# Sixteen-head attention: row maxima subtracted through spare contraction rows instead of one-hot products

### What is the reference?

```python
def _L0_xattn_ref(q, k, v, Wq, bq, Wk, bk, Wv, bv, Wo, bo):   # 16 heads of 8
    qh, kh, vh = proj(q, Wq, bq), proj(k, Wk, bk), proj(v, Wv, bv)
    scores = jnp.einsum('bhqd,bhkd->bhqk', qh, kh) / jnp.sqrt(8)
    attn = jax.nn.softmax(scores, axis=-1)
    out = jnp.einsum('bhqk,bhkd->bhqd', attn, vh)
    return out.transpose(0, 2, 1, 3).reshape(bs, -1, 128) @ Wo.T + bo
...
x = x + jnp.tanh(g_xattn[0]) * _L0_xattn_ref(_layernorm(x), ctx_1024, ctx_1024, ...)
x = x + jnp.tanh(g_ffn[0]) * _L0_ffn_ref(_layernorm(x), ...)       # 16 experts
x = x + jnp.tanh(g_xattn[1]) * _L1_xattn_ref(...)                  # one head
x = x + jnp.tanh(g_ffn[1]) * _L1_ffn_ref(...)                      # quantised
x = x + jnp.tanh(g_xattn[2]) * _L2_xattn_ref(...)                  # 16 heads, as in L0
x = x + jnp.tanh(g_ffn[2]) * _L2_ffn_ref(...)
x = x + jnp.tanh(g_xattn[3]) * _L3_xattn_ref(...)
x = x + jnp.tanh(g_ffn[3]) * _L3_ffn_ref(...)
```

### What was edited?

The two zero contraction rows of each head are used. On the key side ScalarE writes ones into them once per buffer. On the query side they are zero for the first score product, and SP then writes the negated maxima, in two bf16 parts, into them for each batch, with two transfers of 128 packets of 256 bytes. The one-hot products go. A step (TURN_LAG) is added between turning the maxima and the shifted scores, so the later stages are one step later; the schedules of the neighbouring stages shift by one with it. At the start, the step before the first scores is merged into the next. SP sends keys, zeros and queries at fixed steps between the maxima.

```diff
+    NEG_SLOTS = (6, 7)
+    READS = 16 * (2 * len(Q_PARTS) + len(NEG_SLOTS))
-    S_LAG, NEG_LAG, E_LAG, PV_LAG, T_LAG, OUT_LAG = 6, 7, 8, 9, 10, 11
+    S_LAG, NEG_LAG, TURN_LAG, E_LAG, PV_LAG, T_LAG, OUT_LAG = 6, 7, 8, 9, 10, 11, 12
...
-    def clear_parts(self, pool, i):
-        pool.memset(self.parts_t[i][:].bitcast(F32), 0.0).then_inc(self.parts_clear[i], 1)
-    def clear_parts_scalar(self, act, i):
...
+    def mark_slots(self, act, i):
+        rows = self.parts_t[i][:, 1].bitcast(F32)
+        act.activation(rows, self.g["pick"].unsqueeze(2).to_broadcast([128, self.PAIRS, GT // 2]), ACT.Copy)\
+           .then_inc(self.parts_clear[i], 1)
...
+    def send_zeros(self, sp, n):
+        for slot in self.NEG_SLOTS:
+            sp.dma_start(self.parts_t[n % 3][slot:128:8, 0], self.g["zero_rows"][:].unsqueeze(1).to_broadcast([16, self.PAIRS, GT]))\
+              .then_inc(self.part_in[n % 3], 16)
+    def neg_sent(self, eng, n):
+        if n >= 0:
+            eng.wait_ge(self.neg_in[n % 3], 16 * len(self.NEG_SLOTS) * (n // 3 + 1))
+    def send_maxima(self, sp, n):
+        at = T * (n % GB)
+        sp.wait_ge(self.neg_taken, n + 1)
+        for slot in self.NEG_SLOTS:
+            sp.dma_start(self.parts_t[n // GB % 3][slot:128:8, 0, :, at:at + T],
+                         self.negmax_t[n % self.BUFS][slot:128:8].unsqueeze(1).to_broadcast([16, self.PAIRS, T]))\
+              .then_inc(self.neg_in[n % 3], 16)
     def sync(self, sp, between=None):
-        for n in range(GROUPS):
...
+        for n in range(2):
+            self.send_keys(sp, n)
             if between is not None:
                 between(n)
+            self.send_zeros(sp, n)
+            self.send_queries(sp, n, range(3))
+            self.context(sp, n + 2)
+        for s in range(self.TURN_LAG, B + self.TURN_LAG):
+            self.send_maxima(sp, s - self.TURN_LAG)
+            n = s // GB
+            if s % GB == 0 and 2 < n <= GROUPS:
+                self.send_queries(sp, n - 1, range(1, 3))
+                if n + 1 < GROUPS:
+                    self.context(sp, n + 1)
+            if s % GB == 2 and n < GROUPS:
+                self.send_keys(sp, n)
+            if s % GB == 3 and n < GROUPS:
+                self.send_zeros(sp, n)
+                self.send_queries(sp, n, range(1))
...
-            pool.tensor_tensor(neg[:, :, 0:8], self.zeros[:], m[:], ALU.subtract).then_inc(self.neg_step, 1)
...
+            pool.tensor_tensor(neg[:, :, 6:64:8], self.zeros[:], m[:], ALU.subtract).then_inc(self.neg_step, 1)
+            pool.wait_ge(self.neg_step, 2 * n + 1)
+            pool.tensor_tensor(r[:], m[:], neg[:, :, 6:64:8], ALU.add).then_inc(self.neg_step, 1)
+            pool.wait_ge(self.neg_step, 2 * n + 2)
+            pool.tensor_tensor(neg[:, :, 7:64:8], self.zeros[:], r[:], ALU.subtract).then_inc(self.negmax_ready, 1)
...
         def shifted(n, half):
             if half == 0:
-                pe.wait_ge(self.neg_taken, n + 1)
+                self.neg_sent(pe, n)
             reach(pe, self.probs_ready, 2 * n + half)
             for j in range(4):
-                p = 4 * half + j
                 for a in range(2):
-                    lo = 64 * a
-                    pe.matmul(self.ps_e[:, a, j], pt[lo:lo + 64, 1, p, T * j4:T * j4 + T],
-                              pt[lo:lo + 64, 0, p, T * j4:T * j4 + T], start=True, stop=False)
-                for a in range(2):
-                    lo = 64 * a
-                    last = pe.matmul(self.ps_e[:, a, j], pick[lo:lo + 64, p], neg[lo:lo + 64], start=False, stop=True)
+                    lo, p = 64 * a, 4 * half + j
+                    last = pe.matmul(self.ps_e[:, a, j], pt[lo:lo + 64, 1, p, T * j4:T * j4 + T],
+                                     pt[lo:lo + 64, 0, p, T * j4:T * j4 + T], start=True, stop=True)
...
-        n = self.group(s, 2, self.Y_LAG)
+        n = self.group(s, 3, self.Y_LAG)
...
-        n = self.group(s, 3, self.V_LAG)
+        n = self.group(s, 2, self.V_LAG)
...
-                a0.clear_parts_scalar(act, 1)
+                a0.mark_slots(act, 1)
...
-                pool.tensor_copy(pick[:], w["pick"].unsqueeze(2).to_broadcast([128, 8, 128])).then_inc(pick_made, 1)
...
-                    a.tensor(pe, s)
+                    if s != 5:
+                        a.tensor(pe, s, 5 if s == 6 else None)
```

More of the change, by code:

```diff
@@ L151, in __init__ @@
         self.negmax = [sb(f"negmax{i}", [T, 2, 64], BF16) for i in range(self.BUFS)]
-        self.negmax_t = [sb(f"negmax_t{i}", [128, T], BF16) for i in range(2)]
+        self.negmax_t = [sb(f"negmax_t{i}", [128, T], BF16) for i in range(self.BUFS)]
         self.probs = [sb(f"probs{i}", [T, 2, 4, T]) for i in range(2)]
@@ L167, in __init__ @@
         self.v_made, self.v_ready = sem("v_made"), sem("v_ready")
+        self.neg_in = [sem(f"neg_in{i}") for i in range(3)]
         self.parts_clear = [sem(f"parts_clear{i}") for i in range(3)]
@@ L228, in context, with spread @@
           .then_inc(self.ctx_in[n % 3], 16)
-    def spread(self, sp, n, side, parts, order, made):
-        for part in range(3):
+    def spread(self, sp, n, side, parts, order, made, which=range(3)):
+        for part in which:
             sp.wait_ge(made[part], n + 1)
@@ L239, in parts_sent, with send_keys @@
             eng.wait_ge(self.part_in[n % 3], self.READS * (n // 3 + 1))
-    def sync(self, sp, between=None):
-        for n in range(GROUPS):
[L243 to L246, removed]
+    def send_keys(self, sp, n):
+        if n < 3:
+            sp.wait_ge(self.parts_clear[n], 1)
+        reach(sp, self.e_ready, 8 * (n - 2))
+        self.spread(sp, n, 1, self.k_parts[n % 2], self.K_PARTS, (self.k_high, self.k_step, self.k_cut))
@@ new lines, in send_zeros, with send_queries @@
+    def send_zeros(self, sp, n):
+        for slot in self.NEG_SLOTS:
+            sp.dma_start(self.parts_t[n % 3][slot:128:8, 0], self.g["zero_rows"][:].unsqueeze(1).to_broadcast([16, self.PAIRS, GT]))\
+              .then_inc(self.part_in[n % 3], 16)
+    def send_queries(self, sp, n, parts):
+        self.spread(sp, n, 0, self.q_parts[n % 2], self.Q_PARTS, (self.q_high, self.q_step, self.q_cut), parts)
+    def neg_sent(self, eng, n):
+        if n >= 0:
+            eng.wait_ge(self.neg_in[n % 3], 16 * len(self.NEG_SLOTS) * (n // 3 + 1))
@@ L295, in gpsimd, with vector @@
             self.normalise(pool, n, slice(2, GB))
-    def vector(self, dve, s):
+    def vector(self, dve, s, q_step=None):
         def row_maxima(n, half):
@@ L325, in vector @@
                                      ALU.add, ALU.subtract).then_inc(self.k_rest, 1)
-        n = self.group(s, 1)
+        n = self.group(s if q_step is None else q_step, 1)
         if n is not None:
@@ L350, in scalar @@
             act.activation(self.out_h[n % 2][:], self.ps_o[:, 0:2], ACT.Copy).then_inc(self.out_h_ready, 1)
-        n = self.batch(s, self.E_LAG)
+        n = self.batch(s, self.TURN_LAG)
         if n is not None:
             act.wait_ge(self.neg_turned, n + 1)
-            reach(act, self.e_ready, 2 * n - 2)
-            act.activation(self.negmax_t[n % 2][:], self.ps_neg, ACT.Copy).then_inc(self.neg_taken, 1)
+            self.neg_sent(act, n - self.BUFS)
+            act.activation(self.negmax_t[n % self.BUFS][:], self.ps_neg, ACT.Copy).then_inc(self.neg_taken, 1)
         n = self.batch(s, self.PV_LAG)
@@ L390, in scalar, with tensor @@
                            ACT.Copy).then_inc(self.v_ready, 1)
-    def tensor(self, pe, s):
+    def tensor(self, pe, s, q_step=None):
         g, w = self.g, self.w
@@ L409, in shifted @@
             j4 = n % GB
[L410 removed]
+            pt = self.parts_t[n // GB % 3]
             if half == 0:
[L412 removed]
+                self.neg_sent(pe, n)
             reach(pe, self.probs_ready, 2 * n + half)
             for j in range(4):
[L415 removed]
                 for a in range(2):
[L417 to L422 removed]
+                    lo, p = 64 * a, 4 * half + j
+                    last = pe.matmul(self.ps_e[:, a, j], pt[lo:lo + 64, 1, p, T * j4:T * j4 + T],
+                                     pt[lo:lo + 64, 0, p, T * j4:T * j4 + T], start=True, stop=True)
             last.then_inc(self.e_ready, 1)
@@ L435, in values @@
             last.then_inc(self.pv_done, 1)
-        n = self.batch(s, self.E_LAG)
+        n = self.batch(s, self.TURN_LAG)
         if n is not None:
             pe.wait_ge(self.negmax_ready, n + 1)
-            reach(pe, self.out_n_ready, n - 2)
+            reach(pe, self.out_n_ready, n - 3)
             reach(pe, self.neg_taken, n)
@@ L452, in tensor @@
             pe.wait_ge(self.out_h_ready, n + 1)
-            pe.wait_ge(self.neg_taken, min(n + 3, B))
+            pe.wait_ge(self.neg_taken, min(n + 4, B))
             reach(pe, self.out_n_ready, n)
@@ L717, in expert_tensor @@
             last.then_inc(self.down_done, 1)
```

(85 more changed lines are left out.)

8 lines of the change are left out of this document (removed).

### What does the profiler show before the change?

One profiled execution on the slowest core, in us unless ns is written; L12 is line 12 of the kernel. 1 busy time (PEld: TensorE's weight loads), 2 busy tenths in 40 slices (PEclk: granted clock), 3 DMA queues, 4 the chain that ended last, 5 costly groups with the idle time before them and its releaser, 6 DMA issues. The chain is left out here.

```text
span 838.5 us, 20816 instructions
## 1 busy us (share of the span) xinstructions
PE 708.2 (84%) x7954; PEld 488.7 (58%) x7954; DVE 565.4 (67%) x1436; ACT 408.0 (49%) x733; POOL 392.6 (47%) x884
## 2 busy tenths in 40 slices
PE   2489899998999999999798557258999999688884
PEld 1256676775666666666587214136767676476663
DVE  3688777865677766656378688436787786557673
ACT  3266677764222232221465228255767776445551
POOL 7587555753004001010563104856656746558863
PEclk9999999999999999999999658568999999979997
DMA  4645433104444224460110000153333320001011
GB/s 134 176 136 183 133 91 100 55 3 103 103 102 99 68 42 100 102 127 2 35 42 1 0 0 2 34 141 103 102 91 93 100 79 3 14 13 51 26 39 38
DMA packets 63170, 60.13 MB, mean 72 GB/s; under 512 B 4496, under 2 KB 54368, under 8 KB 62816
## 3 DMA queue, kind: packets, MB, share of 16 engines
q1 hardware_dynamic: 62352, 54.85, 25.7%
q10 hardware_dynamic: 720, 3.95, 1.3%
HBM read 31.26 MB, written 2.36 MB: 40 GB/s over the span
## 5 line engine op out<-in xcount | busy, mean ns | idle before, releaser
L82 POOL TENSOR_SCALAR n_eps_var<-n_mv 128x4 f32<-128x4 f32 (+1 forms) x30 | 11.8, 393 | 197.7 <-DVE n_mv L73 183.5
L662 ACT ACTIVATE m_silu<-ps_s 128x512 f32<-128x512 f32 x64 | 38.2, 597 | 117.4 <-PE ps_e L700 115.9
L302 DVE TENSOR_REDUCE a_rowmax<-a_ps_s 128x8 f32<-128x1024 f32 x64 | 78.2, 1222 | 21.0 <-PE a_ps_s L404 19.5
L302 DVE TENSOR_REDUCE a_rowmax<-ps_s 128x8 f32<-128x1024 f32 x64 | 78.1, 1220 | 20.7 <-PE ps_s L404 19.6
L623 DVE TENSOR_TENSOR m_prod<-m_silu,ps_e 128x512 f32<-128x512 f32 x64 | 43.8, 684 | 52.2 <-ACT m_silu L662 52.2
L344 ACT ACTIVATE a_probs<-a_ps_e 128x1024 f32<-128x1024 f32 x64 | 65.6, 1025 | 26.5 <-PE a_ps_e L422 23.1
L344 ACT ACTIVATE a_probs<-ps_e 128x1024 f32<-128x1024 f32 x64 | 65.6, 1025 | 26.3 <-PE ps_e L422 23.0
L699 PE MATMUL ps_s<-m_xs,wp 128*128 128x512 f32 x128 | 67.1, 607 | 0.0
L700 PE MATMUL ps_e<-m_xs,wp 128*128 128x512 f32 x128 | 65.9, 596 | 0.0
L275 POOL TENSOR_TENSOR a_negmax<-a_zeros,a_rowmax 128x16 bf16<-128x16 f32 x64 | 14.3, 223 | 83.2 <-DVE a_rowmax L302 83.2
L628 DVE TENSOR_TENSOR m_hid<-m_prod,a_parts_t 128x512 f32<-128x512 f32 x64 | 44.3, 693 | 7.0
(11 more groups left out here) (385 smaller groups left out, 1903.7 us busy)
## 6 DMA issues: line engine op xcount, KB each, us to landing
a_parts_t<-a_k_parts SPq DMA_DIRECT2D x96, 128.0 KB, 2.5
a_parts_t<-a_q_parts SPq DMA_DIRECT2D x96, 128.0 KB, 2.6
a_parts_t<-combine SPq DMA_DIRECT2D x16, 768.0 KB, 10.0
a_ctx_b<-ctx_t SPq DMA_DIRECT2D x16, 256.0 KB, 3.2
a_parts_t<-combine SPq DMA_DIRECT2D x16, 256.0 KB, 3.9
x<-x_in SPq DMA_DIRECT2D x8, 256.0 KB, 4.1
a_cs<-ctx_t SPq DMA_DIRECT2D x8, 256.0 KB, 2.8
t_cs<-ctx_t SPq DMA_DIRECT2D x8, 256.0 KB, 3.0
```

The costliest lines, as they stand in the source:

```text
L302: dve.tensor_reduce(self.rowmax[n % self.BUFS][:, :, 4 * half:4 * half + 4], self.ps_s, AX.X, ALU.max).then_inc(self.max_ready, 1)
L662: act.activation(self.silu[k % 2][:], self.ps_g[k % 2], ACT.Silu).then_inc(self.silu_ready, 1)
```

### What were the times without the change?

| | |
|---|---|
| median of 3 runs | 843.68 us (838.99 to 843.86) |
| profiled execution | 840.28 us, span 838.5 us |
| TensorE busy | 708.2 us (84%) |
| VectorE busy | 565.4 us (67%) |
| ScalarE busy | 408.0 us (49%) |
| GpSimd busy | 392.6 us (47%) |
| mean DMA rate | 72 GB/s |
| mean granted TensorE clock | 0.937 |

### What happened to the run time?

Slower: a run takes 0.96% more time than it did.

| | before | after |
|---|---|---|
| median | 842.23 us (4 runs) | 850.15 us (4 runs, 846.67 to 850.97) |
| ratio | | 1.0096, 95% interval 1.0066 to 1.0126 |
| profiled execution, span | 840.28 us, 838.5 us | 846.67 us, 844.9 us |
| TensorE busy | 708.2 us | 690.8 us |
| GpSimd busy | 392.6 us | 364.8 us |

A forecast was written before the change was run, and what follows sets the result against it. TensorE's order of work was taken to bound, VectorE close behind. Saving 16 us in groups and perhaps 2 us in fills, less 2 to 3 us in each attention, gave net 12 to 14 us off: 829 us, between 816 and 843.

The forecast's parts named there:

- the time of a pair of maxima: In the attentions, about 6 us from ScalarE's copy to use, against 4 to 6 us for issue, backlog and landing.
- SP's load: SP issues 23 transfers a group instead of 13, 0.63 to 0.73 us each: 14.5 to 16.8 us of 17.6 us.
- The strongest way to the other side: SP's backlog sets the attention group at 19.6 us, 16 groups add 14 us, kernel 856 us; slower was given 0.11.
- The removed products: In attention, 1.9 us a group off TensorE, of which 1.15 us counts in some 14 undisturbed groups: 16 us.
- Its own sum for VectorE: VectorE's 15.0 us an attention group, about 28 instructions with an estimated 0.1 us between neighbours, put near 17.3 us.
- The added step: One more pipeline step in each of two attentions costs 2 to 3 us each in fill and drain.
- ScalarE's smaller fills: ScalarE's fills of the parts become half as large, saving perhaps 2 us.

### Why was the prediction wrong?

The main cause: the change puts transfers between ScalarE's copy of the maxima and TensorE's next product, and too many of them come late, for two reasons that cost about the same. SP, the only queue that issues them, is nearly full; and large weight loads in flight during the first attention delay their landing. With one transfer instead of two for the same rows the kernel went from 850.15 us (ratio to before 1.0096) to 841.18 us (1.000, 0.997 to 1.003); with the expert weights loaded in 24 thin pieces besides, to 831.15 us (0.9888, 0.9843 to 0.9933). By the ratios the first is worth 8 us and the second 9 us. Both cures together make the kernel 1.1% faster than before, where the forecast was 1.7% (829 against 843.68 us). Thin loads in the kernel before changed nothing (ratio 1.0002).

- The step that failed: the time of a pair of maxima. The prediction gave a pair about 6 us from ScalarE's copy to its use, put issue, backlog and landing at 4 to 6 us, and said "It should just fit". The middle was right, a median of 4.3 to 4.4 us from the copy's end to the landing, but the spread was left out: 16 of 64 pairs took over 6 us, up to 10.6 us. For the slowest pair SP started 2.4 us after it was ready, and the transfers took 7.5 us to land instead of 1.9 us; TensorE waited 5.06 us.
- SP's load. The prediction counted 23 issues a group at 0.63 to 0.73 us, 14.5 to 16.8 us in order. That was right: from 600 to 690 us an issue took 0.73 us, 16.7 us a group. What it did not draw from this is that in so full a queue one slip passes to the next: SP waited for 6.4 us of 90 only, and a pair of maxima in an ordinary group started 2.65 us after it was ready. The strongest way to the other side was priced as a group of 19.6 us and 856 us in all. Most groups of the second attention kept at 18.1 to 18.7 us, so the mechanism was named but its shape was wrong: it took the gain away in the steady part and cost real time only in disturbed groups.
- What else uses the DMA engines. In the first attention ScalarE's queue loads 3.5 MB of weights in three pieces, and with the largest in flight the group took 27.0 us instead of 18.8. The prediction left this out and counted that attention's groups as undisturbed. It was the first attention that lost: 201.2 us against 193.3. With the loads moved behind the last keys this group took 17.80 us, and a wait of 2.51 us appeared beside the new place. With the thin loads no pair took longer than 4.7 us from issue to landing.
- TensorE's clock in the first attention. The mean granted clock from 20 to 160 us was 1.00 before and 0.90 after. TensorE stood still from 83.43 to 88.49 us, and from 86 to 93 us it was granted 0.51, near the lower level of 1.2 GHz; eight small products took 0.61 us there and 0.40 us elsewhere. With both cures the clock was back at 1.00, so a part of what they gain may be clock; it was not measured apart. In the kernel before with thin loads it was 0.95 over the same window without a loss of time.
- The removed products. The prediction took 1.9 us a group off TensorE and expected VectorE and the shared score bank to leave 1.15 us of it, a group of 17.6 us. Its own sum for VectorE, 15.0 us and 28 times 0.1 us, makes 17.8 and not 17.3 us. Freed of the late transfers the group is 17.80 us against 18.76, that is 0.96 us. That VectorE's gaps set this is not shown. The trace shows TensorE busy for 1.4 us less a group, and half a microsecond more spent waiting for the row maxima that free the score bank, as the prediction said. The kernel as changed realised 0.1 to 0.6 us, and in one group of the second attention, 21.45 us long, nothing.
- The price of TensorE's work. Putting as many small products back as the change removed cost 14 us (ratio 1.0267 against 1.0096), and an undisturbed group took 18.78 us then, 1.0 us more than 17.80, so even there only half of the 1.9 us counts. If the parts simply add, what the change brings besides must cost 22 us, these 14 and the 8 us of loss; the two cures together give 17 us back.
- The added step. The prediction gave it 2 to 3 us in each attention. The kernel without the maxima's transfers keeps the step, and its second attention is 7.6 us shorter than before; about 0.96 us for each of seven groups would be 6.7 us, so the step cost nothing that can be seen there. In the first attention with both cures, the time from the first rest of the keys to the first update of x is 70.0 us against 66.4, and from there to the last update 122.4 against 126.9. So 3.6 us are lost in its start, where TensorE waits 2.7 us for queries and did not before; the added step and the rearranged start were not tried apart.
- The total. The prediction's 12 to 14 us off 843.68 us are 830 to 832 us; its 829 us lie 1 us below its own sum. The 2 us for ScalarE's smaller fills were not measured by any run.

The Trainium skill, page "DMA: Bandwidth & Descriptors", section "Issuing engines are not separate DMA queues", says that transfers started by scalar, sync or gpsimd run on the same 16 DMA engines and interleave. The trace agrees: with a load of ScalarE's queue in flight, SP's transfers of 32 KB landed 7.5 us after their issue instead of 1.9. The same section calls the time to start a transfer "usually small relative to the DMA itself". Here it was 0.60 us beside 2.2 us to landing, and the issues left SP only 7% of its time to wait; for many small transfers the measurement goes against that sentence.

SP's issues vary also without such a load: at 649.80 us three took 3.03 us and at 655.12 us 1.89. What stretches them was not tried, nor was sending the maxima from the other queue.

### What carries over to other kernels?

A queue that issues transfers is an engine like the others: before work moves onto it, add up its issues and look at its waits to see what is free. If little is, budget the transfer that others wait for by its slowest case and not by its middle one. When a transfer enters a chain that had none, look for every large load that runs at the same time, on whatever queue, for it becomes part of the chain; here thin pieces removed that. Rows at an even stride can share one transfer, and here that was worth 8 us for the same bytes.

### What did the runs show of the hardware?

- An issue on SP took a median of 0.60 to 0.62 us, whether it moved 32 KB in 128 packets of 256 bytes, 64 KB in 256 packets, or 128 KB in packets of 1 KB.
- With 1.9 MB in flight from the other queue, two transfers of 32 KB took 7.5 us from issue to landing, against 1.9 us once it had landed; three issues took 4.17 us, against 1.89 to 3.03 us in a stretch without such a load.
- Transfers of 32 KB took a median of 2.2 us from issue to landing, and those of 64 KB 2.1 us.
